# Two block layers with mixture-of-experts: expert weights spread by DMA, one convolution chunk on TensorE

## Chip, cores and metric

The kernel runs on one core of a Trainium2 chip. The metric is the device time of one execution in microseconds (us); times of several executions are given by their median. The engines are TensorE (PE, matmuls; its weight loads are PEld), VectorE (DVE), ScalarE (ACT), GpSimd (POOL) and SyncE (SP), which here issues DMA transfers alone. TensorE's clock was granted at full speed (2.4 GHz) through the whole profile.

## What is computed

Sixteen sequences of 64 tokens, 128 features, go through two layers, all in float32 at the interface. Each layer is a gated cross-attention onto a context of 64 tokens and 96 features, and a gated feed-forward. The second layer's feed-forward is a mixture of eight experts with a shared ninth; the first layer's has a depthwise convolution between two quantized linear maps.

```
x = x + tanh(g_xattn[0]) * L0_xattn(ctx, layernorm(x), mask, ...)
x = x + tanh(g_ffn[0])   * L0_ffn(layernorm(x), w1, conv_w, conv_b, w2)
x = x + tanh(g_xattn[1]) * L1_xattn(layernorm(x), ctx, Wq, Wk, Wv, Wo, bo)   # 16 heads
x = x + tanh(g_ffn[1])   * L1_ffn(layernorm(x), gate_w, w1, w2, w3, sw1, ...)

def L0_ffn(x):                       # hidden 512 = 4 chunks of 128
    h = bit_linear(x, w1)            # ternary weights, 8-bit activations
    h = silu(depthwise_conv1d(h, conv_w) + conv_b)      # 3 taps along the 64 tokens
    return bit_linear(h, w2)

def L1_ffn(x):                       # 8 experts, top 2
    scores = sigmoid(x @ gate_w.T); sel = top_k(scores + expert_bias, 2)
    s = scores where selected, 0 elsewhere
    out = silu(x @ sw1.T) * (x @ sw3.T) @ sw2.T          # shared expert
    for e in experts:
        r = x * s[e]
        out += s[e] * ((silu(r @ w1[e].T) * (r @ w3[e].T)) @ w2[e].T)
    return out
```

## The kernel before

The 1024 tokens are 8 tiles of 128 (t = 0..7), worked in two halves of 512 tokens (g = 0, 1). Nothing is left to a scheduler: each engine runs a written list of named steps (`PE`, `ACT`, `DVE`, `POOL` at the top of the file), in that order, and `PE_BANKS` says which of the eight PSUM banks each TensorE step writes. A step waits for the steps whose results it reads and, on TensorE, for the step that empties its bank; a step late in one list therefore holds all behind it on that engine. The numbers behind a name are the half or tile, and the chunk, expert or bank half. The names that matter:

- `kT1.g.c`, `v1.t.j` are the keys and values of the second attention. They depend on the loaded context alone. They are 32 TensorE steps of one 128x512 matmul each and stand between the dependent steps of the first layer, where they fill TensorE's waits.
- First attention: `lnT`, `cnT`, `qk0`, `rq` (a power on POOL, four of them), `nqk`, `qkT0`, `S0`, `exp0`, `norm0`, `P0T`, `pv0`, `y0`, `x1`. Then `stats.1`, `rstd.1`, `ln1`, `quant`, `xqT`.
- First feed-forward: `h0.g.c` is the up-projection of chunk c. For chunks in `CONV` TensorE also convolves: three matmuls instead of one, the two others over shifted tokens with weights times taps (`wtap`), and `silu0` reads the bank. For the other chunks ACT scales the bank twice (`yb`), DVE adds one tap (`conv`), POOL the other (`tap`), then `silu0`. Then `zT`, `amc`, `am2`, `s2b`, `zq`, `f0`, `x2`, and `stats.2`, `xb.1`, `rstd.2`, `xnorm.2`, `xT1`, `qT1`.
- Second attention, sixteen units u of half a tile: `S1`, `max1`, `sub1`, `exp1`, `sum1`, `rcp1`, `norm1` (POOL), `P1T`, `pv1`, `y1`, `x3`, `stats3`; per half `rstd.3`, `xnorm.3`, `xT3`.
- Experts, per half g: `gate`, `gsig`, `router` (DVE; weights `cw` of the 8 experts for each token), `cwT` (TensorE, transposes), `cwT_out` (ACT). Then for each expert e = 1..8 `cwb.g.e` spreads row e of the transposed weights to all 128 partitions, a 24-row bf16 matmul with `sel`, for which the weights were split into three bf16 parts (`cs`, `cres`). `xs.g.e` on DVE multiplies the tokens by the weight (`xs`) and the product once more (`xs2`). `G` and `U` are the two matmuls of an expert, `silu`, `hid` (DVE) and `f1` (four matmuls, 128x128, two instructions each) follow; `out` adds to the residual.

The expert part of the loop, before:

```python
i = mm(out[:, :], sel[:, e - 1, :], cwT[:, half_tokens(g)])                          # cwb, TensorE
link(dve.tensor_tensor(xs[:, i % 3, :], xT3[:, half_tokens(g)], b[:, :], ALU.mult))  # xs, DVE
done(dve.tensor_tensor(xs2[:, i % 3, :], xs[:, i % 3, :], b[:, :], ALU.mult), *step)
```

A float32 matmul is two instructions in the trace, a bf16 one is one. The buffers `xs` and `xs2` have three slots each.

Of the kernel before, what the change touches and what calls it, by code (L numbers as in the profile page):

```python
# [1 line left out]
    kT1.0.1 kT1.0.2 kT1.0.5 kT1.0.4 kT1.0.0 kT1.0.3 kT1.0.7 kT1.0.6 kT1.1.7 kT1.1.1 v1.3.0 lnT.0 v1.6.1 v1.2.1 cnT.0  # L2
    kT1.1.6 qk0.3 qk0.2 qk0.0 qk0.1 lnT.1 cnT.1 v1.5.1 kT1.1.2 qk0.4 qk0.5 qkT0.3 qkT0.2 qk0.7 qk0.6 qkT0.1 qkT0.0
    v0.2 S0.0 qkT0.4 qkT0.5 kT1.1.4 v0.3 v0.0 qkT0.6 qkT0.7 wsum v0.1 P0T.0 S0.1 P0T.1 v1.0.0 pv0.0 kT1.1.3 y0.0 P0T.2
    kT1.1.5 v1.1.1 v1.7.1 v1.5.0 v1.7.0 P0T.3 v1.0.1 pv0.1 v1.6.0 xqT.0 y0.1 h0.0.1 h0.0.0 h0.0.2 h0.0.3 v1.4.0 zT.0.1
    zT.0.3 v1.2.0 zT.0.2 zT.0.0 xqT.1 v1.4.1 h0.1.1 s2b.0 h0.1.2 h0.1.0 zT.1.2 f0.0 h0.1.3 zT.1.1 zT.1.0 zT.1.3
    kT1.1.0 v1.1.0 v1.3.1 s2b.1 xT1.0 qT1.0.5 qT1.0.0 qT1.0.2 f0.1 qT1.0.6 qT1.0.7 qT1.0.1 qT1.0.4 qT1.0.3 xT1.1 S1.1
    qT1.1.7 qT1.1.2 S1.0 qT1.1.4 qT1.1.3 qT1.1.5 qT1.1.6 S1.2 P1T.2 qT1.1.1 P1T.0 qT1.1.0 S1.3 S1.4 P1T.3 S1.5 P1T.1
    pv1.1 pv1.0 P1T.6 y1.1 P1T.7 y1.0 pv1.3 P1T.4 S1.6 P1T.5 y1.3 P1T.11 pv1.2 P1T.8 S1.7 P1T.9 P1T.10 y1.2 pv1.5
    P1T.12 pv1.4 y1.5 P1T.13 P1T.14 y1.4 xT3.0 P1T.15 pv1.6 gate.0 pv1.7 y1.6 y1.7 cwT.0 U.0.0 cwb.0.1 cwb.0.5 cwb.0.3  # L10
    cwb.0.6 cwb.0.4 G.0.0 U.0.1 G.0.1 G.0.3 U.0.3 xT3.1 cwb.0.2 f1.0.0 G.0.4 gate.1 G.0.2 U.0.4 U.0.6 U.0.2 G.1.0
    G.0.6 f1.0.1 cwT.1 cwb.0.8 f1.0.2 G.0.5 U.0.5 cwb.1.2 f1.0.3 cwb.1.4 cwb.1.1 cwb.0.7 f1.0.4 G.0.8 U.0.8 G.0.7
    U.1.1 U.0.7 G.1.1 f1.0.5 G.1.2 f1.0.6 U.1.4 f1.0.7 U.1.2 f1.0.8 cwb.1.8 cwb.1.6 f1b.0 U.1.0 G.1.4 cwb.1.5 f1.1.0
    cwb.1.3 cwb.1.7 f1.1.1 G.1.5 U.1.5 G.1.3 f1.1.2 U.1.3 G.1.8 U.1.7 f1.1.3 G.1.6 f1.1.4 U.1.6 f1.1.5 G.1.7 f1.1.6
    U.1.8 f1.1.7 f1.1.8 f1b.1
"""
ACT = """
    kT1_out.0.1 kT1_out.0.2 kT1_out.0.5 kT1_out.0.4 kT1_out.0.0 gates kT1_out.0.3 kT1_out.0.7 kT1_out.0.6 kT1_out.1.7
    kT1_out.1.1 v1_out.3.0 lnT_out.0 v1_out.6.1 v1_out.2.1 cnT_out.0 kT1_out.1.6 sq.3 sq.2 sq.0 sq.1 lnT_out.1
    cnT_out.1 v1_out.5.1 kT1_out.1.2 sq.4 sq.5 qkT0_out.2 sq.7 qkT0_out.3 qkT0_out.1 qkT0_out.0 sq.6 v0_out.2  # L20
    qkT0_out.4 exp0.0 qkT0_out.5 exp0.1 qkT0_out.6 qkT0_out.7 v0_out.1 P0T_out.0 kT1_out.1.4 v0_out.0 P0T_out.1 exp0.2
    oT0_out.0.0 oT0_out.0.1 exp0.3 v1_out.0.0 P0T_out.2 v0_out.3 kT1_out.1.5 v1_out.1.1 kT1_out.1.3 v1_out.7.1 ln1.0
    v1_out.7.0 P0T_out.3 v1_out.0.1 v1_out.5.0 oT0_out.1.1 oT0_out.1.0 v1_out.6.0 xqT_out.0 yb.0.1 yb.0.0 ln1.1
    silu0.0.1 silu0.0.3 v1_out.4.0 silu0.0.2 silu0.0.0 v1_out.2.0 xqT_out.1 v1_out.4.1 yb.1.1 silu0.1.2 yb.1.0
    silu0.1.1 silu0.1.0 silu0.1.3 kT1_out.1.0 v1_out.1.0 v1_out.3.1 xT1_out.0 qT1_out.0.5 qT1_out.0.0 qT1_out.0.2
    qT1_out.0.6 qT1_out.0.7 qT1_out.0.1 qT1_out.0.4 qT1_out.0.3 xT1_out.1 qT1_out.1.7 qT1_out.1.2 exp1.2 qT1_out.1.4
    qT1_out.1.3 exp1.0 qT1_out.1.5 qT1_out.1.6 exp1.3 P1T_out.2 exp1.1 qT1_out.1.1 P1T_out.0 qT1_out.1.0 exp1.4 exp1.6
# [11 lines left out]
    conv.1.1 amc.1.2 conv.1.0 x2.0 stats.2.0 amc.1.1 amc.1.0 amc.1.3 am2.1 xnorm.2.0 zq.1 x2.1 stats.2.1 xnorm.2.1
    max1.3 max1.2 sub1.2 sub1.3 max1.0 sub1.0 sum1.2 rcp1.2 max1.1 sum1.0 rcp1.0 sub1.1 max1.5 max1.4 sum1.3 sub1.4  # L40
    sum1.1 rcp1.3 rcp1.1 max1.6 sub1.6 max1.7 sub1.7 sum1.6 sub1.5 rcp1.6 sum1.7 max1.8 rcp1.7 max1.11 max1.9 max1.10
    sum1.4 sum1.5 sub1.11 rcp1.4 sub1.10 x3.1 x3.0 rcp1.5 sum1.11 rcp1.11 sum1.10 sub1.8 max1.13 sub1.9 sum1.8 rcp1.8
    sum1.9 x3.3 rcp1.9 rcp1.10 max1.12 stats3.0 sub1.12 stats3.3 max1.14 sum1.12 sub1.13 rcp1.12 sub1.14 sum1.13 x3.2
    rcp1.13 sum1.14 rcp1.14 stats3.2 max1.15 sub1.15 stats3.1 x3.5 sum1.15 rcp1.15 xnorm.3.0 stats3.5 x3.4 stats3.4
    router.0 x3.6 stats3.6 x3.7 stats3.7 xs.0.1 xs.0.3 xnorm.3.1 hid.0.0 hid.0.1 xs.0.4 xs.0.2 hid.0.3 xs.0.6 router.1
    hid.0.2 xs.0.5 hid.0.4 hid.0.6 hid.0.5 xs.0.8 xs.0.7 xs.1.1 hid.0.8 xs.1.2 xs.1.4 hid.0.7 hid.1.1 hid.1.2 out.0.0
    out.0.1 hid.1.0 xs.1.5 hid.1.4 xs.1.3 xs.1.7 xs.1.8 hid.1.5 hid.1.3 xs.1.6 hid.1.6 hid.1.7 hid.1.8 out.1.0 out.1.1
# [33 lines left out]

# [1090 lines left out]
```

How the kernel before makes its waits and increments, by code:

```python
        def wait(eng, semaphore, value):  # L280
            if waited.get((eng.engine, semaphore.name), 0) < value:
                waited[eng.engine, semaphore.name] = value
                eng.wait_ge(semaphore, value)
# [48 lines left out]
        @block.sync  # L332
# [26 lines left out]
                for t in tiles(g):  # L359
                    for j in range(2):
                        need(sp, "v1", t, j)
            sp.dma_start(w1[:, :, :], w1_d.rearrange("p (e d) -> p e d", d=P)).then_inc(s["in_w1"], 16)
            sp.dma_start(w3[:, :, :], w3_d.rearrange("p (e d) -> p e d", d=P)).then_inc(s["in_w3"], 16)
            out_v = out_d.rearrange("(t p) d -> p t d", p=P)
            for g in range(2):
                for k in range(2):
                    need(sp, "out", g, k)
                    sp.dma_start(out_v[:, pair(g, k), :], outb[:, pair(g, k), :]).then_inc(s["out_done"], 16)
            sp.wait_ge(s["out_done"], 64)
# [1 line left out]
        @block.gpsimd  # L371
# [3 lines left out]
            def link(ins):  # L375
                links[0] += 1
                ins.then_inc(s["pool_link"], 1)
                pool.wait_ge(s["pool_link"], links[0])
# [29 lines left out]
                    link(pool.tensor_scalar(bo0, bo0, gates[:, 0:1], None, ALU.mult))  # L409
                    done(pool.tensor_scalar(bo1, bo1, gates[:, 1:2], None, ALU.mult), *step)
                elif name == "rstd":
                    k, g = a
                    if k < 3:
                        pool.wait_ge(*at["stats", k, g])
                    else:
                        for t in tiles(g):
```

## Time and profile before

| | us |
|---|---|
| median of 3 runs | 199.94 (199.81 to 200.73) |
| the profiled execution | 200.57 |
| its span in the trace | 198.8 |
| TensorE busy | 190.4 (96%) |
| VectorE busy | 141.6 (71%) |
| ScalarE busy | 110.5 (56%) |
| GpSimd busy | 64.0 (32%) |
| DMA, mean over the span | 36 GB/s |

The span is what the trace covers, from the first instruction to the last; the execution's own time is 1.77 us more, and the median of the runs lies 0.63 us under the profiled execution. A chain of waits follows the last instruction back to what released it, step by step. The timeline of an engine gives its instructions in order of time, merged where they are alike, with the idle time before them in brackets.

### The profile page before, as it was taken

How to read it: one execution, taken by the hardware profiler on the slowest of the kernel's cores; microseconds unless marked ns; L12 is line 12 of the kernel's file. 1: busy time of each engine (PE TensorE's matmuls, PEld its weight loads, DVE VectorE, ACT ScalarE, POOL GpSimd, SP SyncE). 2: the span in 40 equal slices, each digit the busy share in tenths (PEclk: the TensorE clock that was granted, in tenths of full speed). 3: DMA queues.
4: the chain of work that ended last, by engine and by line, in shares of the span. 5: the costliest groups of instructions: out<-in, count | busy, mean ns of one | idle time of the engine just before them, and what ended most of it. 6: DMA issues, size and time to landing. Idle time of an engine off the chain costs nothing.

```text
span 198.8 us, 5182 instructions
## 1 busy us (share of the span) xinstructions
PE 190.4 (96%) x2112; PEld 126.0 (63%) x2112; DVE 141.6 (71%) x352; ACT 110.5 (56%) x225; POOL 64.0 (32%) x78
## 2 busy tenths in 40 slices
...
DMA packets 3657, 7.20 MB, mean 36 GB/s; under 512 B 369, under 2 KB 1874, under 8 KB 3634
## 3 DMA queue, kind: packets, MB, share of 16 engines
q1 hardware_dynamic: 2912, 5.82, 8.9%
...
## 4 chain that ended last, share of the span: by engine, by line
PE 80%; DVE 7%; ACT 6%; POOL 3%; issue 2%; DVEq 0%
PE bank L904 68%; PE bank L900 9%; ACT layer L529 2%; PE bank L909 2%; ACT xn L548 2%; DVE xn L651 1%; POOL rs L432 1%; DVE stats L669 1%; DVE x L748 1%; ACT L577 1%; POOL xb L451 1%; DVE x L798 1%; POOL rs L435 1%; PE bank L1031 0%; DVE conv_ws L716 0%
## 5 line engine op out<-in xcount | busy, mean ns | idle before, releaser
L638 ACT ACTIVATE yz<-bank 128x512 f32<-128x512 f32 x18 | 10.6, 597 | 36.5 <-PE bank L904 36.3
L904 PE MATMUL bank<-v,wc 128*128 128x512 f32 x64 | 30.3, 595 | 0.0
L473 POOL TENSOR_TENSOR layer<-layer,rr 128x512 f32<-128x512 f32 x16 | 16.5, 1045 | 24.4 <-DVE rr L825 24.4
L904 PEld LDWEIGHTS bank<-w,yz 128*128 128x128 f32 x144 | 18.3, 191 | 7.6 <-issue 6.5
L884 DVE TENSOR_TENSOR yz<-yz,bank 128x512 f32<-128x512 f32 x18 | 12.3, 685 | 10.8 <-PE bank L904 7.0
L904 PE MATMUL bank<-w,yz 128*128 128x128 f32 x144 | 19.9, 281 | 0.0
L904 PEld LDWEIGHTS bank<-v,wc 128*128 128x128 f32 x64 | 11.2, 191 | 9.2 <-issue 8.8
L900 PE MATMUL bank<-ident,layer 128*128 128x128 f32 x104 | 15.9, 280 | 0.7 <-POOL layer L468 0.6
L904 PE MATMUL bank<-ctxT,wc 96*128 96x512 f32 x32 | 15.3, 600 | 0.6 <-issue 0.6
L904 PE MATMUL bank<-xT,w_q 128*128 128x512 f32 x32 | 15.1, 603 | 0.7 <-issue 0.7
L904 PE MATMUL bank<-wc,ctxT 96*128 96x512 f32 x32 | 15.6, 596 | 0.0
L904 PE MATMUL bank<-w_o,layer 128*128 128x128 f32 x128 | 15.6, 277 | 0.0
L904 PEld LDWEIGHTS bank<-w_o,layer 128*128 128x128 f32 x128 | 14.8, 192 | 0.1
L900 PEld LDWEIGHTS bank<-ident,layer 128*128 128x128 f32 x104 | 11.3, 141 | 3.2 <-issue 2.1
L873 DVE TENSOR_TENSOR v<-xT,bank 128x512 f32<-128x512 f32 x16 | 10.9, 682 | 3.3 <-PE bank L904 3.3
L591 ACT ACTIVATE yz<-bank 128x512 f32<-128x512 f32 x16 | 9.5, 595 | 6.1 <-PE bank L904 5.9
L503 ACT ACTIVATE kT<-bank 128x512 f32<-128x512 f32 x16 | 9.7, 604 | 5.7 <-PE bank L904 5.7
L804 DVE TENSOR_REDUCE nm<-bank 128x8 f32<-128x512 f32 x16 | 10.5, 675 | 3.3 <-PE bank L904 3.3
L614 ACT ACTIVATE layer<-bank 128x512 f32<-128x512 f32 x16 | 8.9, 595 | 4.8 <-PE bank L904 4.8
L595 ACT ACTIVATE layer<-layer 128x512 f32<-128x512 f32 x16 | 10.1, 630 | 2.4 <-DVE layer L816 2.3
L874 DVE TENSOR_TENSOR v<-v,bank 128x512 f32<-128x512 f32 x16 | 11.0, 687 | 0.6
L816 DVE TENSOR_TENSOR layer<-bank,nm 128x512 f32<-128x512 f32 x16 | 10.8, 680 | 0.8 <-PE bank L900 0.4
...
## 6 DMA issues: line engine op xcount, KB each, us to landing
wc<-in_w_dram SPq DMA_DIRECT2D x2, 576.0 KB, 4.3
w<-in_w_dram SPq DMA_DIRECT2D x1, 576.0 KB, 3.6
...
out_dram<-xq SPq DMA_DIRECT2D x4, 128.0 KB, 1.8
...
```

Source lines behind the costliest of these rows:

```text
L473: done(pool.tensor_tensor(e, e, rr1[:, u, :].unsqueeze(2).broadcast_to([P, C1, HD]), ALU.mult), *step)
L503: done(act.activation(kT1[:, g, c, :], ps("kT1", g, c)[:, :], ACT.Copy), *step)
L591: done(act.activation(qT1[:, g, c, :], ps("qT1", g, c)[:, :], ACT.Copy), *step)
L595: done(act.activation(E1[:, u % 4, :], E1[:, u % 4, :], ACT.Exp, scale=HD**-0.5), *step)
L638: done(act.activation(sl[:, i % 3, :], ps("G", g, e)[:, :], ACT.Silu), *step)
L804: done(dve.tensor_reduce(nm1[:, u, :], grouped(ps("S1", u // 2, n=u % 2)[:, :], HD), AX.X, ALU.max, negate=True), *step)
L816: done(dve.tensor_tensor(grouped(E1[:, u % 4, :], HD), grouped(ps("S1", u // 2, n=u % 2)[:, :], HD), nm1[:, u, :].unsqueeze(2).broadcast_t ...
L873: link(dve.tensor_tensor(xs[:, i % 3, :], xT3[:, half_tokens(g)], b[:, :], ALU.mult))
L874: done(dve.tensor_tensor(xs2[:, i % 3, :], xs[:, i % 3, :], b[:, :], ALU.mult), *step)
L884: done(dve.tensor_tensor(hd[:, i % 4, :], sl[:, i % 3, :], ps("U", g, e)[:, :], ALU.mult), *step)
L900: i = pe.transpose(out[0:n_out, n * P:(n + 1) * P], src, ident[:, :])
L904: return pe.matmul(out, lhsT, rhs, start=start, stop=stop, skip_group_check=True)
```

## The change

1. **Weights to all partitions.** `cwb` is gone from TensorE. `cwT` is now a float32 transpose into 8 rows, and `sel`, `identb`, `cs`, `cres` with their memsets and casts go. For each half SP waits for `S1` of that half and `cwT_out.g`, and issues eight DMA transfers, each of which reads one row of `cwT` (one SBUF partition, 2 KB) and writes it to 128 partitions of `cwb`, which takes the place of the spent keys `kT1` (256 KB each, sixteen in all). Each has its own semaphore, and `xs.g.e` waits for it.
2. **The second product moves to POOL.** DVE's `xs` makes one product, from two SBUF operands. The new step `xs2.g.e` on POOL makes the other, also from two SBUF operands. `G` needs `xs`, `U` needs `xs2`.
3. **One chunk convolved on TensorE.** `CONV = (3,)`. Chunk 2 goes the way of chunks 0 and 1; `wtap` and the transfer `in_taps` are half as wide.
4. **Orders anew.** All four lists and `PE_BANKS` are other ones.

```diff
-CONV = (2, 3)
+CONV = (3,)
...
-        cs = sb("cs", [P, T, 24], bf16)
-        cwT = sb("cwT", [24, T * P], bf16)
+        cwT = sb("cwT", [E, T * P])
...
+        cwb = kT1
...
+            for g in range(2):
+                for t in tiles(g):
+                    need(sp, "S1", t)
+                need(sp, "cwT_out", g)
+                for e in range(1, EN):
+                    sp.dma_start(cwb[:, g, e - 1, :], cwT[e - 1:e, half_tokens(g)].unsqueeze(1).broadcast_to([1, P, HN])
+                                 ).then_inc(s[f"in_cw{g}_{e}"], 16)
...
+                elif name == "xs2":
+                    g, e = a
+                    i = g * E + e - 1
+                    need(pool, "xs", g, e)
+                    if i >= 3:
+                        need(pool, "U", (i - 3) // E, (i - 3) % E + 1)
+                    done(pool.tensor_tensor(xs2[:, i % 3, :], xs[:, i % 3, :], cwb[:, g, e - 1, :], ALU.mult), *step)
...
                     if i >= 3:
                         old = ((i - 3) // E, (i - 3) % E + 1)
                         need(dve, "G", *old)
-                        need(dve, "U", *old)
+                        need(dve, "xs2", *old)
...
-                    b = ps("cwb", g, e)
-                    link(dve.tensor_tensor(xs[:, i % 3, :], xT3[:, half_tokens(g)], b[:, :], ALU.mult))
-                    done(dve.tensor_tensor(xs2[:, i % 3, :], xs[:, i % 3, :], b[:, :], ALU.mult), *step)
+                    wait(dve, s[f"in_cw{g}_{e}"], 16)
+                    b = cwb[:, g, e - 1, :]
+                    done(dve.tensor_tensor(xs[:, i % 3, :], xT3[:, half_tokens(g)], b, ALU.mult), *step)
...
-                        i = pe.transpose(out[0:24, m * HD:(m + 1) * HD].bitcast(bf16), cs[:, t, :], identb[:, :])
-                elif name == "cwb":
-
-                    g, e = a
-                    pe.wait_ge(*at["cwT_out", g])
-                    i = mm(out[:, :], sel[:, e - 1, :], cwT[:, half_tokens(g)])
+                        i = pe.transpose(out[0:E, m * P:(m + 1) * P], cw[:, t, :], ident[:, :])
```

How the order moves, at three places. In the rows a matmul of the float32 kind is one row entry; `v,wc` are G and U of the routed experts, `xT,wc` those of the shared one, `w,yz` is f1, `w_o,layer` is y1, `layer,v` is pv1, `w,xT` is gate.

TensorE where the first half's routing weights are transposed (`identb,cs`, and now `ident,cw`), before:

```order
L904 MATMUL bank<-layer,v 64x64 x32
L904 MATMUL bank<-w,xT 128x8 x4
L904 MATMUL bank<-layer,v 64x64 x32
L904 MATMUL bank<-w_o,layer 128x128 x16
L1098 MATMUL bank<-identb,cs 24x128 x4
L904 MATMUL bank<-xT,wc 128x512
L904 MATMUL bank<-cwT,sel 128x512 x5
L904 MATMUL bank<-xT,wc 128x512
L904 MATMUL bank<-v,wc 128x512 x4
```

and after:

```order
L900 MATMUL bank<-w,xT 128x8 x4
L900 MATMUL bank<-xT,wc 128x512
L896 MATMUL bank<-ident,layer 128x128 x4
L900 MATMUL bank<-xT,wc 128x512
L900 MATMUL bank<-w_o,layer 128x128 x8
L896 MATMUL bank<-ident,layer 128x128 x4
L1093 MATMUL bank<-ident,cw 8x128 x4
L900 MATMUL bank<-w_o,layer 128x128 x8
L900 MATMUL bank<-layer,v 64x64 x32
L900 MATMUL bank<-w,yz 128x128 x4
L900 MATMUL bank<-v,wc 128x512
```

Two steps of attention (y1.5 and pv1.7) and the shared expert's f1.0.0 now stand between the transposes and the first routed matmul, G.0.1; the shared G and U have moved ahead of the transposes.

TensorE around the transposes of the second half, `xT1.1` (`ident,xn`); `xT,w_q` is qT1, `kT,yz` is S1, `w_downq,yz` is f0. Before:

```order
L904 MATMUL bank<-w_downq,yz 128x128 x16
L904 MATMUL bank<-xT,w_q 128x512 x5
L900 MATMUL bank<-ident,xn 128x128 x4
L904 MATMUL bank<-kT,yz 64x64 x32
L904 MATMUL bank<-xT,w_q 128x512 x2
```

and after:

```order
L900 MATMUL bank<-w_downq,yz 128x128 x16
L900 MATMUL bank<-xT,w_q 128x512
L900 MATMUL bank<-kT,yz 64x64 x64
L896 MATMUL bank<-ident,xn 128x128 x4
L900 MATMUL bank<-kT,yz 64x64 x64
L900 MATMUL bank<-xT,w_q 128x512 x5
```

One matmul of qT1 and two steps of S1 stand between f0.1 and xT1.1, where five of qT1 stood.

VectorE from the routing weights to the fifth product (`v<-xT,kT` is xs, `yz<-yz,bank` is hid), after the change:

```order
L854 SCALAR_TENSOR_TENSOR cw<-rank,sc 128x32
L835 SCALAR_TENSOR_TENSOR x<-bank,gates,xb 128x128
L880 TENSOR_TENSOR yz<-yz,bank 128x512
L683 BN_STATS stats<-x 128x6
L684 BN_AGGR mv<-stats 128x2
L835 SCALAR_TENSOR_TENSOR x<-bank,gates,xb 128x128
L683 BN_STATS stats<-x 128x6
L684 BN_AGGR mv<-stats 128x2
L870 TENSOR_TENSOR v<-xT,kT 128x512 x4
L835 SCALAR_TENSOR_TENSOR x<-bank,gates,xb 128x128
```

Where each weight had two products in a row, four single products now stand together, and each waits for its own transfer.

## Rows read from the trace of the kernel before

**Rows 1.** The page: busy time and share of the span, and the chain of waits.
```profile
PE 190.4 (96%) x2112; PEld 126.0 (63%) x2112; DVE 141.6 (71%) x352; ACT 110.5 (56%) x225; POOL 64.0 (32%) x78
PE 80%; DVE 7%; ACT 6%; POOL 3%; issue 2%; DVEq 0%
```

**Rows 2.** Busy us by stretch: PE, PEld, DVE, ACT, POOL; clock, DMA share, GB/s.
```profile
0.00:52.34 52.34, 49.30 (x461) 31.63 (x461) 32.00 (x101) 39.12 (x103) 33.28 (x44) 1.00 0.27 89
52.34:79.56 27.22, 26.85 (x117) 14.93 (x117) 20.99 (x56) 18.29 (x30) 9.13 (x11) 1.00 0.08 22
79.56:89.93 10.37, 8.76 (x39) 4.14 (x37) 7.20 (x21) 5.74 (x10) 2.53 (x3) 1.00 0.34 115
89.93:132.49 42.56, 42.17 (x1073) 34.85 (x1073) 36.93 (x82) 30.08 (x53) 17.76 (x18) 1.00 0.01 3
132.49:195.40 62.91, 62.91 (x426) 40.15 (x427) 43.63 (x91) 17.25 (x30) 1.26 (x2) 1.00 0.02 5
195.40:198.80 3.40, 0.44 (x4) 0.24 (x3) 0.88 (x2) 0.00 (x0) 0.00 (x0) 0.99 0.26 77
```

**Rows 3.** Groups by shape: operands, count | busy us, mean ns | idle before.
```profile
L503 ACT ACTIVATE kT<-bank 128x512 f32<-128x512 f32 x16 | 9.7, 604 | 5.7 <-PE bank L904 5.7
L874 DVE TENSOR_TENSOR v<-v,bank 128x512 f32<-128x512 f32 x16 | 11.0, 687 | 0.6
L1098 PE MATMUL bank<-identb,cs 128*24 128x128 bf16 x8 | 0.8, 221 | 0.0
```

**Rows 4.** TensorE's timeline: start, duration, operands, count, idle before in brackets.
```profile
55.47 5.26 PE L904 MATMUL bank<-lnT,yz 128*128 128x512 f32 x12
60.57 1.02 PE L904 MATMUL bank<-wc,ctxT 96*128 96x512 f32 x2
...
135.59 1.16 PE L904 MATMUL bank<-layer,v 64*64 64x64 f32 x64
136.68 3.84 PE L904 MATMUL bank<-w_o,layer 128*128 128x128 f32 x32
...
141.83 1.25 PE L904 MATMUL bank<-cwT,sel 24*128 24x512 bf16 x5
143.01 1.12 PE L904 MATMUL bank<-xT,wc 128*128 128x512 f32 x2
143.97 3.60 PE L904 MATMUL bank<-v,wc 128*128 128x512 f32 x8
...
147.94 0.39 PE L904 MATMUL bank<-cwT,sel 24*128 24x512 bf16 x1
148.25 1.16 PE L904 MATMUL bank<-w,yz 128*128 128x128 f32 x8
```

**Rows 5.** TensorE's timeline: f0.1, xT1.1 with its wait, and S1.1.
```profile
83.65 1.05 PE L904 MATMUL bank<-w_downq,yz 128*128 128x128 bf16 x16
...
89.93 0.63 PE L900 MATMUL bank<-ident,xn 128*128 128x128 f32 x4 [0.87 <-DVE xn L651]
90.49 1.16 PE L904 MATMUL bank<-kT,yz 64*64 64x64 f32 x64
```

**Rows 6.** GpSimd's timeline: a pair of bias adds early in the program.
```profile
15.97 2.51 POOL L451 TENSOR_TENSOR xb<-x,rows 128x512 f32<-128x512 f32 x2
```

**Rows 7.** VectorE's timeline: the same normalization at two times.
```profile
11.51 1.10 DVE L651 TENSOR_SCALAR xn<-x,mv,rs 128x128 f32<-128x128 f32 x4
...
15.64 3.18 DVE L651 TENSOR_SCALAR xn<-x,mv,rs 128x128 f32<-128x128 f32 x4 [0.89 <-POOL rs L435]
```

**Rows 8.** DMA issues of the page: KB each, median us from issue to landing.
```profile
w<-in_w_dram SPq DMA_DIRECT2D x1, 576.0 KB, 3.6
out_dram<-xq SPq DMA_DIRECT2D x4, 128.0 KB, 1.8
```

**Rows 9.** The page: packets of SP's queue; SP's timeline: one issue.
```profile
q1 hardware_dynamic: 2912, 5.82, 8.9%
...
79.83 0.43 SPq L363 DMA_DIRECT2D wc<-in_w_dram  x1
```

More of the change, by code:

```diff
@@ L1 @@
 PE = """
[L2 to L15, printed above, removed]
+    kT1.0.2 kT1.0.0 kT1.0.5 kT1.0.7 kT1.0.4 kT1.0.6 kT1.0.3 kT1.0.1 cnT.0 kT1.1.2 v1.7.1 lnT.0 kT1.1.1 cnT.1 qk0.1
+    qk0.0 qk0.2 qk0.3 lnT.1 v0.0 qk0.5 qk0.4 qk0.6 qkT0.1 qkT0.0 qk0.7 v1.1.0 qkT0.2 qkT0.3 kT1.1.7 S0.0 qkT0.4 qkT0.5
@@ new lines @@
+    v1.6.0 qkT0.7 v0.1 qkT0.6 kT1.1.6 v1.5.0 S0.1 P0T.0 P0T.1 wsum v1.0.0 pv0.0 v0.2 y0.0 v0.3 kT1.1.5 P0T.3 P0T.2
+    v1.0.1 pv0.1 v1.1.1 v1.2.0 v1.3.1 y0.1 xqT.0 v1.6.1 h0.0.1 h0.0.2 h0.0.3 h0.0.0 v1.3.0 kT1.1.3 kT1.1.4 xqT.1
+    v1.7.0 zT.0.1 zT.0.3 zT.0.0 zT.0.2 v1.2.1 h0.1.1 s2b.0 h0.1.0 h0.1.3 h0.1.2 f0.0 zT.1.3 v1.5.1 zT.1.0 kT1.1.0
+    zT.1.1 v1.4.1 v1.4.0 xT1.0 zT.1.2 qT1.0.1 qT1.0.5 s2b.1 qT1.0.0 qT1.0.2 qT1.0.4 qT1.0.6 qT1.0.3 f0.1 qT1.0.7 S1.1
+    S1.0 xT1.1 S1.2 S1.3 qT1.1.2 qT1.1.6 qT1.1.5 qT1.1.3 qT1.1.7 P1T.0 qT1.1.4 qT1.1.1 P1T.3 P1T.2 P1T.1 qT1.1.0 pv1.1
@@ L16 @@
+    f1b.1
 """
 ACT = """
[L18 to L27, printed above, removed]
```

106 lines of the change are left out of this document (52 added, 54 removed), and 9 rows, old and new, of the table PE_BANKS.

## The prediction, made before the changed kernel ran

> **What bounds the kernel now.** I read the page first. TensorE is busy for 190.4 of 198.8 us, and the chain of waits lies on it for 80% of the span [rows 1]. The table by stretch then shows where the missing 8.4 us are [rows 2]: TensorE idles 3.0 us before the first transposed quantized half (xqT.0, at 52.34), 0.4 us up to xT1.0 (79.56), 1.6 us up to xT1.1 (89.93), 0.4 us in the second attention, nothing in the 62.9 us after it, and 3.0 us at the end, where only the last output and its transfer remain. So TensorE's list is the bound, and most of all in the expert part: there every microsecond taken off TensorE is worth a microsecond, as long as the other engines deliver. VectorE is busy for 43.6 of those 62.9 us and for 36.9 of the 42.6 before; GpSimd for 1.3 of the 62.9, so it has room there. What has to be asked of the change is whether it takes work off TensorE, and which of TensorE's waits it opens.
>
> The sum is made on the profiled execution: its span of 198.8 us, 1.8 us around it, and the median of the runs 0.6 us below it. A span of S thus stands for a median of S + 1.1.
>
> **What leaves TensorE.** The start of one row to the start of the next is what a step costs there, since matmuls overlap [rows 4]. Five cwb take from 141.83 to 143.01, 0.24 us each; one that stands alone takes from 147.94 to 148.25, 0.31 us. Sixteen cost 3.8 to 5.0 us; nearly two thirds stand in runs, so 4.25. Two chunks convolved on TensorE take from 55.47 to 60.57, 2.55 us each; a chunk that is only projected is one 128x512 float32 matmul, which is 0.86 (four v,wc take 3.60 in all, with the last one's overlap). Chunk 2 thus gives back 1.7 us in each half, 3.35 in all. The float32 transposes of the weights are dearer: four of such a kind take 0.6 us [rows 5] where eight bf16 ones were busy for 0.8 [rows 3], so about 0.3 more for the eight. TensorE's work goes from 190.4 to 190.4 - 4.25 - 3.35 + 0.3 = **183.1 us**. If it idled as before, the span would be 183.1 + 8.4 = 191.5.
>
> **What goes elsewhere.** VectorE loses the second product, 11.0 us [rows 3], and the splitting of the weights; it gains the tap of two chunks. GpSimd gains sixteen products of two full SBUF operands. The nearest row is xb, also two SBUF operands of 128x512: 2.51 us for two [rows 6], 1.26 each, so 20 us, in a stretch where it was idle. One expert costs TensorE G, U and f1: 0.86 + 0.86 + 1.0 = 2.7 us (f1 is the w,yz row, less its overlap) [rows 4]. GpSimd needs 1.3 of them, and VectorE 0.69 for xs and as much for hid. Neither is a bound by throughput. None of the terms below is throughput, then; they are places where TensorE waits.
>
> **Front, to xqT.0.** Of the 32 steps of keys and values, 22 now stand ahead of xqT.0 where there were 26, and y0.1 has moved ahead of it. TensorE's work there falls from 49.3 to 49.3 - 3.5 + 0.9 = 46.7 us. These steps covered a serial chain (four rq powers on GpSimd, exp0, wquant, stats, ln1, quant). The new order starts that chain sooner: eight kT1, cnT, two fillers and lnT precede the first qk0, some two fillers fewer. Walked through with the durations of before, the chain lets TensorE arrive at xqT.0 about 1.7 us sooner, not 2.6, so the idle time grows from 3.0 to 3.9: 50.6 us. Bounds: 49.7 (nothing more idle) and 52.5 (the chain does not move).
>
> **First feed-forward, xqT.0 to xT1.0.** Four fillers more (+3.5), the convolution less (-3.35), y0.1, zT.1.2 and s2b.1 no longer in it (-1.9): 26.85 becomes 25.1 us of work. Chunk 2 now takes two more ScalarE copies, a VectorE tap and a GpSimd tap; TensorE has four fillers ahead of zT.0.1 to cover them, and I find it waiting some tenths at each of the zT. I take 1.2 us of idle time instead of 0.4: 26.3 us; bounds 25.5 and 29.
>
> **xT1.0 to xT1.1.** This is where the new order looks worst. From the end of f0.1 (84.7) to xT1.1 (89.93) before, 5.2 us pass [rows 5], all of it a chain: x2.1 on VectorE, stats.2.1, xb.1.1 on GpSimd (it stands ahead of rstd.2.1 in its list), the power, xnorm.2.1. Five qT1 covered 4.5 of it, and 0.9 was idle. In the new order one qT1 and two S1 (1.16 each with the overlap) cover 0.9 + 2.2 = 3.1. So TensorE waits 2.1 us for the same chain. With 0.4 us at zT.1.2, which waits for the last tap of chunk 2, the stretch is 8.76 + 2.2 (the S1) + 1.0 (zT.1.2, s2b.1) + 2.5 = 14.4 us. Bound below: 1.5 less, if f0.1 itself comes late and the chain has started beside it.
>
> **Attention, experts and end.** TensorE's work was 42.2 + 62.9 + 0.4 = 105.5 us [rows 2]. Two S1 are already done (-2.2), cwb is gone (-4.25), the transposes cost 0.3: 99.4. Idle before: 0.4 and 3.0 at the end; I take 0.6 and 3.0.
>
> New waits arise with the first routed expert. Behind cwT.0 stand y1.5, pv1.7 and f1.0.0, 1.8 + 1.1 + 0.95 = 3.8 us of cover (two y1 take 3.84 with the overlap, a pv1 goes from 135.59 to 136.68 [rows 4]), then G.0.1. In that time ScalarE copies the weights (0.6 [rows 3]), SP issues (0.43 each [rows 9]), the first 256 KB land, and VectorE makes xs (0.7). For the landing there are two rows [rows 8]: 128 KB to memory in 1.8 us, 576 KB in 3.6. On the line between them 256 KB take 2.3; the ends give 1.8 and 3.6. The sum is 0.6 + 2.3 + 0.7 and some 0.2 of semaphores: 3.8, just covered; 1.3 us late at the far end. The next transfers follow 0.4 us (issue) to 1.0 us (4 ns per KB, the slope of that line) after one another, against 2.7 us that TensorE takes for an expert. I take 0.4 us. While SP waits for cwT_out, nothing but the output transfers stands behind it in its queue, and these come much later. On VectorE four xs stand in a row, so x3.7 and hid wait behind any late one.
>
> GpSimd then makes xs2.0.1, .2 and .3, 1.3 us each, and U.0.3 is the first to want them: it comes 3.8 + 0.9 (G) + 1.8 (y1.7) + 0.9 (G) = 7.4 us after cwT.0, while xs2.0.3 is ready at about 3.8 + 3 x 1.3 = 7.7, if nothing holds GpSimd. That something may hold it is shown by two normalizations: four tiles took 1.10 us at 11.51, and 3.18 us at 15.64, when GpSimd ran xb, two SBUF operands, from 15.97 to 18.48 [rows 6, 7]. The two engines do not run freely beside each other. The Trainium skill says (SBUF — State Buffer, Who interferes with whom) that VectorE with two SBUF inputs and a GpSimd instruction that reads SBUF exclude each other for the whole instruction; those rows agree for one kind of VectorE instruction, and the new xs and xs2 are the pair that the page names. With exclusion, one or two xs go between the xs2, and U.0.3 comes 1 to 2 us late. I take 1.1, so 1.5 us for the start of the experts; the later ones are staggered, and 2.7 us per expert holds 0.7 + 1.3 even one after the other.
>
> **Sum.** 50.6 + 26.3 + 14.4 + 99.4 + 0.6 + 1.5 + 3.0 = 195.8 us of span: 183.1 of work and 12.7 idle. Median: 195.8 + 1.8 - 0.6 = **197.0 us**, 1.5% below 199.94. The saving on TensorE is 7.3 us, and 4.3 of it come back as waits.
>
> **Rivals.**
> *The order covers everything.* If TensorE idles no more than before, the span is 191.5 and the median 192.6. For it: before, a written order left 0.4 us in 105 us of attention and experts [rows 2]. Against: the count at xT1.1.
> *VectorE and GpSimd hold each other up all through the experts.* If each of the sixteen xs waits out a whole xs2, VectorE needs 0.69 + 1.27 + 0.69 = 2.65 us per expert, as much as TensorE, and everything else on its list (router, normalization at 1.1 to 3.2) shows on TensorE: some 4.5 us instead of my 1.5. Span 198.8 and more, median about 200. It decides once more than half of the xs are held.
> *The transfers are served one packet after another, slower than before.* All 128 packets of a transfer read one SBUF partition. SP's queue moved 2912 packets in 8.9% of sixteen engines' time [rows 9]: 0.089 x 16 x 198.8 / 2912 = 97 ns each. Sixteen at a time, 128 packets are 0.8 us; one at a time they are 12.4. Eight then take 99 us, and the second half cannot start before the first has ended, since router.1 stands behind xs.0.8 on VectorE. With cwT.0 at 136: 136 + 2 + 99, 4 for router.1 and cwT.1, 2 + 99, 5 for the last expert: 347 us. TensorE hides up to 2.7 us per transfer, so it decides above that. For it: every packet has the same source. Against: nothing that the trace shows; but every read of rows 9 had its source in memory, and the one SBUF source, the output's [rows 8], is spread over all partitions, so no row speaks on it directly. The Trainium skill (SBUF — State Buffer, Door 1: The DMA port swizzle) says that eight partitions share one port of 27.2 GB/s; by that, as an estimate, a transfer takes 9.6 us, and the kernel about 303. I hold it as a real chance, and the time would be far outside the range.
>
> **Chances.** The forecast, 195 to 199: 0.47. Full cover, 192 to 195: 0.12. Engines held up, 199 to 204: 0.19, most of it within 0.5% of before. Serial transfers, 220 and up: 0.20. Something else: 0.02. The range of 192 to 204 leaves out two in ten. A difference of 0.5% (198.9 to 200.9) is about what a measurement of this kernel can tell from no change. Faster by more: 0.57; within: 0.14; slower by more: 0.29.
>
> **What would show it.** TensorE's busy time 183, with 16 DMA rows of 256 KB from cwT landing in 2 to 3 us; a wait of about 2 us of PE for DVE xn at xT1.1; waits of PE for POOL v (xs2) of 1 to 2 us in the expert part; xs on VectorE spread from 0.7 us upwards where GpSimd works. I am wrong if the landing times grow by several us from one transfer to the next (serial), if PE waits for POOL again and again (held up), or if the wait at xT1.1 is missing.

## The result, and the profile after

| | before | after |
|---|---|---|
| median of the runs, us | 200.25 (199.81 to 200.73) | 322.82 (321.26 to 323.26) |
| span of the profiled execution | 198.8 | 320.8 |
| TensorE busy | 190.4 | 201.9 |

The changed kernel takes 1.611 times as long, 95% interval 1.603 to 1.618. The forecast was 197.0; the time lies far outside its range of 192 to 204, and inside the rival of serial transfers. Here and below a median is over all executions of a kernel, while its ratio leaves out those more than 1.5% above its fastest.

The page of the changed kernel: busy time, granted clock and bytes in 40 slices of 8 us, SP's queue, the chain of waits by engine, two groups (busy us, mean ns of one, idle time before them and its releaser), and the issues of the new transfers.

```profile
PE 201.9 (63%) x2088; PEld 132.0 (41%) x2088; DVE 132.3 (41%) x330; ACT 111.3 (35%) x229; POOL 80.2 (25%) x90
...
PEclk9999999998999999995755555779665585567599
...
GB/s 242 306 0 3 4 1 76 0 0 144 5 5 1 4 4 2 4 14 27 28 27 29 35 27 27 28 24 9 27 28 27 27 35 27 28 27 26 36 0 33
...
q1 hardware_dynamic: 5216, 9.81, 46.4%
...
PE 30%; SPq 28%; DMA 20%; DVE 9%; POOL 6%; issue 4%; ACT 2%; DVEq 0%
...
L900 PE MATMUL bank<-v,wc 128*128 128x512 f32 x64 | 44.5, 811 | 94.6 <-DVE v L870 94.6
L870 DVE TENSOR_TENSOR v<-xT,kT 128x512 f32<-128x512 f32 x16 | 10.9, 691 | 134.5 <-DMA kT<-cwT 134.3
...
kT<-cwT SPq DMA_DIRECT2D x16, 256.0 KB, 32.0
```

Read the groups first: TensorE idles 94.6 us ahead of the routed matmuls and waits there for VectorE's xs; VectorE's xs in turn idles 134.3 us for the transfers `kT<-cwT`. Nearly half of the chain is SP's queue and DMA, of which [rows 1] shows nothing. The transfers land 32 us after their issue in the median, where [rows 8] had 1.8 and 3.6. The line of bytes shows how: from the slice in which they begin it stands mostly at 27 to 28 GB/s, with one gap between the two halves. Of SP's queue, 2304 more packets [rows 9] took 0.464 x 16 x 320.8 - 0.089 x 16 x 198.8 = 2099 us, 0.9 us each in place of 0.1.

VectorE's timeline of the changed kernel, the first xs (start, duration, idle before in brackets), and SP's timeline, the issues of the two halves:

```profile
151.66 0.69 DVE L870 TENSOR_TENSOR v<-xT,kT 128x512 f32<-128x512 f32 x1 [9.88 <-DMA kT<-cwT]
161.22 0.69 DVE L870 TENSOR_TENSOR v<-xT,kT 128x512 f32<-128x512 f32 x1 [8.86 <-DMA kT<-cwT]
170.84 0.69 DVE L870 TENSOR_TENSOR v<-xT,kT 128x512 f32<-128x512 f32 x1 [8.93 <-DMA kT<-cwT]
```

```profile
139.77 55.32 SPq L369 DMA_DIRECT2D kT<-cwT  x8
...
221.24 55.41 SPq L369 DMA_DIRECT2D kT<-cwT  x8
```

Each xs starts when its transfer lands, 9.6 us after the one before: 256 KB in 9.6 us are 27.3 GB/s. SP stands in its sixteen issues for 55.3 + 55.4 = 110.7 us, 6.9 each; it had needed 0.43 for one [rows 9]. Between the two halves it waits for cwT.1 and its copy.

Busy us by stretch of the changed kernel, the columns of [rows 2]:

```profile
50.00:76.00 26.00, 25.41 (x100) 12.66 (x100) 19.26 (x48) 21.33 (x36) 11.18 (x13) 1.00 0.07 23
76.00:92.00 16.00, 13.19 (x172) 8.13 (x172) 10.90 (x31) 7.75 (x12) 3.02 (x4) 0.89 0.21 76
92.00:130.00 38.00, 36.09 (x972) 29.52 (x972) 32.74 (x76) 26.19 (x49) 15.63 (x16) 1.00 0.01 3
130.00:140.00 10.00, 9.54 (x75) 8.04 (x71) 8.87 (x22) 6.50 (x11) 2.09 (x2) 1.00 0.01 2
140.00:220.00 80.00, 29.17 (x159) 16.59 (x158) 13.82 (x31) 5.84 (x11) 10.10 (x9) 0.64 0.82 27
236.00:310.00 74.00, 26.23 (x90) 16.49 (x90) 9.90 (x16) 3.48 (x6) 8.83 (x7) 0.64 0.74 27
```

Up to 140 us it is a kernel like the one before; the time is lost behind that, in two batches of eight transfers. The stages of the span: cwT.0 at 138.5; the copy and the first issue 1.3; eight landings up to 216.3, 76.5; router.1 (it stands behind xs.0.8 on VectorE), cwT.1, the copy and the issue at 221.24, 4.9; eight landings up to 299.1, 77.9; and 21.7 to the end.

The last 21.7 us are a consequence of the written order. In VectorE's list xs.1.8 stands ahead of hid.1.2, both `out.0` and all later hid, and its transfer lands last. TensorE's timeline of the changed kernel around it:

```profile
288.29 1.02 PE L900 MATMUL bank<-v,wc 128*128 128x512 f32 x2
300.64 2.05 PE L900 MATMUL bank<-w,yz 128*128 128x128 f32 x8 [11.33 <-DVE yz L880]
302.48 1.91 PE L900 MATMUL bank<-v,wc 128*128 128x512 f32 x2
```

It waits 11.3 us for a hid whose inputs were long there, and finds 17 us of matmuls queued up.

### The profile page after: what moved, and what is told of

The parts are those of the page before. It is cut to its first block, busy times and chain, and to the rows that moved or that the text cites. A ratio compares the mean times of both kernels' runs of the same rounds, so it can differ in the third digit from the quotient of the medians.

```text
span 320.8 us, 5148 instructions
## 1 busy us (share of the span) xinstructions
PE 201.9 (63%) x2088; PEld 132.0 (41%) x2088; DVE 132.3 (41%) x330; ACT 111.3 (35%) x229; POOL 80.2 (25%) x90
## 3 DMA queue, kind: packets, MB, share of 16 engines
q10 hardware_dynamic: 722, 1.06, 1.1%
## 4 chain that ended last, share of the span: by engine, by line
PE 30%; SPq 28%; DMA 20%; DVE 9%; POOL 6%; issue 4%; ACT 2%; DVEq 0%
SPq L369 28%; PE bank L900 24%; DMA kT<-cwT 20%; PE bank L896 4%; POOL rq L439 2%; POOL yz L458 2%; PE bank L905 1%; ACT xn L551 1%; DVE xn L653 1%; POOL xb L447 1%; DVE yz L790 1%; POOL rs L431 1%; POOL rs L428 1%; DVE stats L671 1%; DVE x L750 0%
## 5 line engine op out<-in xcount | busy, mean ns | idle before, releaser
L900 PE MATMUL bank<-v,wc 128*128 128x512 f32 x64 | 44.5, 811 | 94.6 <-DVE v L870 94.6
L870 DVE TENSOR_TENSOR v<-xT,kT 128x512 f32<-128x512 f32 x16 | 10.9, 691 | 134.5 <-DMA kT<-cwT 134.3
L900 PEld LDWEIGHTS bank<-v,wc 128*128 128x128 f32 x64 | 14.0, 253 | 108.8 <-issue 82.9
L466 POOL TENSOR_TENSOR v<-v,kT 128x512 f32<-128x512 f32 x16 | 20.2, 1268 | 142.9 <-DVE v L870 128.8
L900 PEld LDWEIGHTS bank<-w,yz 128*128 128x128 f32 x144 | 22.1, 223 | 21.3 <-DVE yz L880 14.0
L900 PE MATMUL bank<-w,yz 128*128 128x128 f32 x144 | 22.7, 309 | 11.3 <-DVE yz L880 11.3
L900 PE MATMUL bank<-w_o,layer 128*128 128x128 f32 x128 | 16.9, 286 | 0.3 <-issue 0.3
L900 PEld LDWEIGHTS bank<-w_o,layer 128*128 128x128 f32 x128 | 16.1, 201 | 2.1 <-issue 2.0
L896 PE MATMUL bank<-ident,layer 128*128 128x128 f32 x104 | 14.8, 277 | 0.8 <-DVE layer L735 0.7
L653 DVE TENSOR_SCALAR xn<-x,mv,rs 128x128 f32<-128x128 f32 x24 | 10.1, 483 | 3.3 <-POOL rs L431 3.3
```

The source lines that it names most:

```text
L466: done(pool.tensor_tensor(xs2[:, i % 3, :], xs[:, i % 3, :], cwb[:, g, e - 1, :], ALU.mult), *step)
L653: return dve.tensor_scalar(dst[:, t, :], src[:, t, :], mv[:, k, t, 0:1], rs[:, k + 1, t:t + 1], ALU.subtract, ALU.mult)
L870: done(dve.tensor_tensor(xs[:, i % 3, :], xT3[:, half_tokens(g)], b, ALU.mult), *step)
L896: i = pe.transpose(out[0:n_out, n * P:(n + 1) * P], src, ident[:, :])
L900: return pe.matmul(out, lhsT, rhs, start=start, stop=stop, skip_group_check=True)
```

## The experiments

Four things could have made the transfers slow: the port of the source (theory A: neighbouring partitions share it), the one source partition itself (B), transfers from SBUF to SBUF as such (C), and their number of packets. Later runs ask what the rest of the change is worth. Every ratio is against the kernel before, run on the same chip (medians 200.6 to 200.9). e2, e3, e4 and e5 were executed once each.

### Where the source lies: e1, e3, e4

All three put sixteen copies of the eight weights side by side on VectorE ahead of the transposes (one more copy there, 0.43 us), so that the transposed weights fill 128 partitions. In e1 and e4 the copies of an expert lie eight partitions apart, in e3 beside each other.

```diff
 e1: sixteen source partitions, 8 apart
+cwT[e - 1:P:E, half_tokens(g)].unsqueeze(1).broadcast_to([16, P // 16, HN])
 e4: four source partitions, 8 apart
+cwT[e - 1:4 * E:E, half_tokens(g)].unsqueeze(1).broadcast_to([4, P // 4, HN])
 e3: four source partitions, side by side
+cwT[16 * e - 16:16 * e - 12, half_tokens(g)].unsqueeze(1).broadcast_to([4, P // 4, HN])
```

> The changed kernel, but the routing weights are copied 16 times ahead of the transposes, so that each expert's row lies in 16 partitions, 8 apart, and each of them is read 8 times by the transfer. The bytes and the number of packets of a transfer are the same. Theory A (a small group of neighbouring partitions has one way out for DMA reads, of about 27 GB/s: 256 KB in 9.6 us): these 16 partitions lie in 8 such groups, so a transfer takes 1.2 us after the one before, the first lands 2 to 2.5 us after its issue, and the kernel is near the prediction, 197 to 199 us with 0.5 us for the copy. Theory B (many packets that read one and the same partition are served one after another, whatever the group): 8 readers per partition, 0.6 us per transfer, the same kernel time. Theory C (packets from SBUF to SBUF are slow whatever their source): 9.6 us per transfer, 323 us.

> As the run with copies, but each expert's 16 copies lie in neighbouring partitions, and the transfer reads 4 of them (partitions 0 to 3, 16 to 19, ...), each 32 times. Theory A: the four lie in one group, so 9.6 us per transfer and about 323 us. Theory B: 32 readers per partition instead of 128, 2.4 us per transfer, the kernel below 215 us.

> The twin of the run before: the transfer reads 4 copies again, each 32 times, but they are 8 partitions apart (0, 8, 16, 24 for the first expert). Theory A: four groups, 2.4 us per transfer, the kernel 197 to 215 us. Theory B: 2.4 us too. If it takes 9.6 us, neither the group nor the partition is the cause but the number of sources.

Measured: e1 203.27 us (200.86 to 205.98; ratio 1.009, 1.005 to 1.012), e3 284.94, e4 218.84; the landings of e1 are some 1.3 us apart. The totals that theory A gave were all missed: 197 to 199 for e1, 323 for e3, 197 to 215 for e4. VectorE's timeline of e3, first xs:

```profile
152.40 0.69 DVE L876 TENSOR_TENSOR v<-xT,kT 128x512 f32<-128x512 f32 x1 [10.28 <-DMA kT<-cwT]
161.93 0.69 DVE L876 TENSOR_TENSOR v<-xT,kT 128x512 f32<-128x512 f32 x1 [8.83 <-DMA kT<-cwT]
170.10 0.69 DVE L876 TENSOR_TENSOR v<-xT,kT 128x512 f32<-128x512 f32 x1 [7.49 <-DMA kT<-cwT]
```

and of e4:

```profile
144.28 0.69 DVE L876 TENSOR_TENSOR v<-xT,kT 128x512 f32<-128x512 f32 x1 [2.70 <-DMA kT<-cwT]
146.75 0.69 DVE L876 TENSOR_TENSOR v<-xT,kT 128x512 f32<-128x512 f32 x1 [1.78 <-DMA kT<-cwT]
149.33 0.69 DVE L876 TENSOR_TENSOR v<-xT,kT 128x512 f32<-128x512 f32 x1 [1.88 <-DMA kT<-cwT]
```

e3 and e4 move the same bytes in the same packets, from four partitions each; they differ only in which four. Side by side the second landing follows 9.5 us after the first, as with one partition; eight apart it is 2.6. So neither the single partition (B) nor SBUF as a source (C) is slow: the neighbours share the way out (A). What was tried are four neighbours; how far such a group reaches the runs don't show. Later transfers of e3 follow closer, the fourth xs 5.6 us after the third. There the rows of the next expert lie sixteen partitions on; two transfers that overlap, each with a way out of its own, would explain it, but no run shows that apart. The page of e1 adds its bytes in slices of 5.1 us, and the landing time:

```profile
GB/s 174 340 313 32 0 3 2 3 3 2 64 55 0 0 0 32 203 0 5 3 2 3 3 3 3 6 0 3 130 218 68 0 0 151 222 41 51 0 0 55
...
kT<-cwT SPq DMA_DIRECT2D x16, 256.0 KB, 4.9
```

Its profiled execution was the longest of ten. Sixteen partitions 8 apart gave twice the rate of four, not four times; the expectation had put them into eight groups, 1.2 us a transfer, and 1.3 fits that. e1 brought some 120 of the 123 us back, and still isn't as fast as the kernel before.

### Half the bytes: e5

```diff
-        cwT = sb("cwT", [E, T * P])
+        cwT = sb("cwT", [E, T * P], bf16)
```

> The changed kernel with the token weights kept as bf16 (rounded, so the outputs differ a little): the same 16 transfers, each from one partition to all 128 with the same number of packets, but of 1,024 bytes, 128 KB instead of 256 KB. Theory A (the source partition's port gives out 27 GB/s): 4.8 us between landings. The first eight run from about 142 to 181 us, the second eight follow a second router step and run from about 184 to 223; with the 10 us of work behind the last one the time is 232 to 238 us. Rival (what costs is the number of packets that read one partition, 9.6 us whatever their size): still 9.6 us between landings and 320 us.

Measured: 249.69 us. VectorE's timeline, the second to fourth xs:

```profile
150.20 0.69 DVE L871 TENSOR_TENSOR v<-xT,kT 128x512 f32<-128x512 f32 x1 [5.05 <-DMA kT<-cwT]
155.00 0.69 DVE L871 TENSOR_TENSOR v<-xT,kT 128x512 f32<-128x512 f32 x1 [4.10 <-DMA kT<-cwT]
159.75 0.69 DVE L871 TENSOR_TENSOR v<-xT,kT 128x512 f32<-128x512 f32 x1 [4.06 <-DMA kT<-cwT]
```

The distance is 4.8 us, as theory A had it: bytes set it, not packets. The total was missed by 12 us. I had put 3 us between the last landing of the first half and the first issue of the second, at 184; that issue came at 190.65, and the first xs of that half at 197.62, with 7.3 us idle ahead of it. And I had 10 us of work behind the last landing, where the written order makes some 19: xs.1.8 is at 228.88, the span ends at 248.0.

### No transfers at all: e2, e7

e2 is the changed kernel with the eight issues of each half left out; xs and xs2 multiply by what the buffer happens to hold, so the weighting is not computed. e7 is e2 with xs2 on VectorE, as steps of its own.

> The changed kernel without the sixteen transfers: xs and xs2 multiply by the old keys that lie in the same place, so the experts' part of the output is not the reference's. It shows the rest of the change alone. By the terms of my sum: 195.8 less 0.4 for the landing, a span of 195 to 196, PE's wait for xnorm at xT1.1 2.1 us as in the changed kernel, a wait of PE for xs2 of about 1 us. If VectorE and GpSimd hold each other up all through the experts: span 199 or more, and many xs over 1 us long.

> The kernel with no transfers of e2 (token weights replaced by old keys in the buffer), and the second multiplication by them (xs2) on VectorE instead of GpSimd. Theory (VectorE and GpSimd hold each other up when both run tensor_tensor on 128 x 512 elements in SBUF): every xs and xs2 on VectorE takes 0.69 us, the 1.3 us wait of TensorE for the first xs2 falls to under 0.5, and the time is 196.2 to 197.5 us against 197.9. Rival (the long ones were slow for another reason, such as their operands): xs still takes 1.06 us in the mean, and the added 16 instructions on VectorE cost, 198.5 to 200.

Measured: e2 197.94 us, span 196.2; e7 197.61 (196.97 to 198.33; ratio 0.985, 0.980 to 0.990). Groups of e2 (xs2 on GpSimd, then xs on VectorE), and its waits of TensorE (us in all, times, longest):

```profile
L463 POOL TENSOR_TENSOR v<-v,kT 128x512 f32<-128x512 f32 x16 | 22.7, 1436 | 24.5 <-DVE v L869 12.5 <-PE bank L899 11.9
L869 DVE TENSOR_TENSOR v<-xT,kT 128x512 f32<-128x512 f32 x16 | 16.3, 1056 | 2.8 <-POOL v L463 2.3 <-ACT cwT L626 0.3
```

```profile
PE bank L895 <- DVE xn L650: 3.8, 2, 2.1
PE bank L899 <- issue: 2.9, 5, 1.6
PE bank L899 <- POOL v L463: 1.3, 1, 1.3
```

Groups of e7, xs2 and xs both on VectorE:

```profile
L869 DVE TENSOR_TENSOR v<-v,kT 128x512 f32<-128x512 f32 x16 | 11.0, 691 | 3.0 <-PE bank L899 2.5
L862 DVE TENSOR_TENSOR v<-xT,kT 128x512 f32<-128x512 f32 x16 | 10.8, 685 | 0.6 <-ACT cwT L619 0.3
```

With GpSimd beside it an xs takes 1.06 us in the mean and an xs2 1.44; with GpSimd out of it xs takes 0.69, every time, and in the changed kernel, where the transfers kept the two apart, they took 0.69 and 1.27. So the two do hold each other up. The second rival's price was too high, though: TensorE waited once for xs2, 1.3 us, and e2's one execution, with GpSimd at work, lies within the four of e7, with 16 more instructions on VectorE. GpSimd had room, but moving xs2 there gained nothing that these runs can tell. e7 came a little above the 196.2 to 197.5 that I had for it.

### What remains of the transfers: e8, e14, e11

e8 is e1 with xs2 on VectorE. e14 is e8 with the issues in the order in which TensorE takes the experts. e11 is e14 with weights rounded to bf16, half the bytes.

```diff
-                for e in range(1, EN):
+                for e in (1, 2, 3, 4, 6, 7, 5, 8) if g == 0 else (1, 2, 3, 4, 6, 5, 8, 7):
```

> The kernel with transfers from sixteen copies of each weight row (e1) and xs2 on VectorE. By the same theory the 1.2 us wait for the first xs2 on GpSimd goes and xs comes back to 0.69 us, while the first landing stays 3.2 us behind its copy: 201 to 202.5 us against 203.3 for e1 (and 200.6 before). Rival (transfers bound that stage, 1.3 us each): no change, 203 to 204 us.

> e8 (weights in full precision) with the transfers issued in the order in which TensorE takes the experts, the half of e11 that leaves the outputs as they are. e11 took 2.2 us off e8; if the order did it (expert 6 no longer stands behind expert 5): 200.5 to 201.5. If the bytes did it: 202.3 to 203.

> The best that I can make of the transfers: e8 with the token weights rounded to bf16 (half the bytes, outputs differ a little) and the transfers issued in the order in which TensorE takes the experts. If port time is what is left of the 5 us between e8 and the kernel with no transfers: waits of TensorE for xs fall from 4.0 to under 2 us and the time to 200 to 201 us. Rival (SyncE's time to issue, 1.1 us for each transfer, sets their distance): landings stay 1.1 to 1.3 us apart, 201.5 to 202.5 us.

Measured: e8 202.79 us (ratio 1.011, 1.006 to 1.016; expected 201 to 202.5), e14 202.28 (1.007, 1.005 to 1.010), e11 200.61 (198.43 to 203.05; 0.995, 0.991 to 0.999). TensorE's waits, first e14:

```profile
PE bank L906 <- DVE v L869: 3.4, 4, 1.3
```

then e11:

```profile
PE bank L907 <- DVE v L870: 1.3, 1, 1.3
```

So it is the bytes and not the order: e14's waits for xs are 3.4 us against e8's 4.0, e11's 1.3. The page of e11 lists its transfers at 2.4 us from issue to landing, e14's at 4.8. e11 is the one version with transfers that isn't slower than the kernel before. Its ratio is 0.5% below 1, with an interval that nearly reaches 1, and its median over all executions only 0.2 us below, so a gain can hardly be told from none; and it pays with rounded weights. At full precision none came as low.

### The chunk by itself: e6, e9, e10, e12, e13

These keep the weights on TensorE and take only `CONV = (3,)`. e6 keeps the order of before, with chunk 2's new steps put in. e9 has the changed kernel's lists up to the last qT1 of the first half, and those of before behind it; e10 keeps the changed lists further, to S1.4. e12 and e13 are e9 and e10 with GpSimd's constants in another order:

```diff
-    consts1 consts2 consts0 rstd.0.0 rstd.0.1 biases ... tap.0.2 ...
+    consts0 consts1 rstd.0.0 rstd.0.1 biases ... tap.0.2 consts2 ...
```

> The kernel before with the second part of the change alone: TensorE convolves one chunk of the feed-forward instead of two, ScalarE, VectorE and GpSimd take the other (order of the kernel before, the new steps put behind those of chunk 0); the weights still go out on TensorE. By the prediction's sum: TensorE loses 3.35 us of work in the stage from xqT.0 to the first query transposes, and at most 1 us of it comes back as a wait on the longer vector chain: 197.3 to 198.5 us against 200.6. Rival (the chain there was as long as the work, so the work only turns into waits): 200 to 201 us. If the part loses outright (chunk 2's chain of activation, convolution and tap ends after the first transposes need it): over 201.5.

> The two parts of the change taken apart at another place: the kernel before with one chunk convolved on TensorE, as in e6, but with the changed kernel's own order of all four engines up to the last query transposes of group 0 (qT1.0.7), and from there the order of the kernel before, weights on TensorE. S1.1 and S1.0 are put ahead of xT1.1, as the changed kernel has them. My reading of e2 (xT3.0 at 129.9 us against 132.5 before, and 66.3 us from there to the end in both) is that all that the change can gain lies in this front part, and that e6 lost by its order (waits of 2.4 and 2.2 us for ScalarE and VectorE): 198.0 to 199.0 us, faster than both kernels. Rival (one chunk less on TensorE can't be hidden by the vector engines in any order): 200.5 us or more.

> As e9, with the changed kernel's order kept further, to S1.4 and the first pv1.1 of the second attention (100 scores, transposes and exponentials more), and the order of the kernel before from there. If the gain of e2 at xT3.0 comes in part from the order of the attention: 197.3 to 198.2 us, below e9. Rival (all of it is the chunk): as e9 to 0.3 us.

> e9 with GpSimd's constants in another order: the identity first and the long selector constants (about 5 us on GpSimd) behind the taps of group 0. In e9 TensorE waited 2.9 us for the identity and xT1.0 came at 82.6 us against 77.4 in e2, which has no selector constants. If that is all that ailed e9: xT1.0 at 77.4 to 78 us, 5 us less in all, 200.5 to 202.5. Since xT1.1 to the end took e9 109.4 us and the kernel before 108.9 with two score steps more in it, I expect 201.5, no gain over before. Rival (the chunk on the vector engines gives its 3.4 us once the start is free): 198 to 199.

> e10 with the same change to GpSimd's constants. e10 was 2.1 us faster than e9, so the changed kernel's order of the attention carries that much: 199 to 200.5 us, at or just below before. Rival (the start was hidden by other work, so nothing comes back): 204 to 206.

Measured: e6 204.13 us (ratio 1.014, 1.006 to 1.022), e9 207.65 (1.033, 1.029 to 1.037), e10 205.56 (1.022, 1.018 to 1.027), e12 203.89 (1.014, 1.011 to 1.018), e13 203.32 (1.012, 1.008 to 1.016). All five intervals lie above 1, that of e9 alone wholly above 1.02. My expectations held only in part (the direction of e12 and e13 from e9 and e10, by 3.8 and 2.2 us instead of 5), and the gains of e6, e9 and e10 did not come. TensorE's waits in e6, and its stretch from 52 to 80 us:

```profile
PE bank L901 <- ACT yz L578: 2.4, 1, 2.4
PE bank L905 <- DVE yz L791: 2.2, 1, 2.2
...
52.00:80.00 28.00, 23.34 (x94) 13.47 (x93) 19.67 (x49) 18.77 (x32) 11.04 (x13) 0.88 0.07 22
```

and in e9:

```profile
PE bank L901 <- DVE xn L652: 3.7, 3, 1.7
PE bank L905 <- POOL minus_half L388: 2.9, 1, 2.9
```

In e6 TensorE waits 2.4 us for chunk 2's activation (zT) and 2.2 for zq: the longer chain has no cover there. These 4.6 us, less the 3.4 of convolution, are only part of its loss: xT1.0 comes 4.6 us later than before (84.1 for 79.6), since the granted clock is 0.88 in this stretch, where it was 1.00 before [rows 2]. The one execution of e6 with a clock of 1.00 throughout took 202.36 us, 1.5 above the kernel before. In e9 it waits at the very start, since the changed kernel's list puts `consts2` ahead of the identity matrix. That costs nothing where `consts2` is one memset and one select; with the selector for TensorE's cwb in it, it keeps GpSimd for 6 us. I had carried an order over to a kernel in which one of its steps costs some ten times as much. e13, free of that, gives a fairer account. TensorE's timeline of e13, xT1.0 and xT1.1:

```profile
78.17 0.63 PE L901 MATMUL bank<-ident,xn 128*128 128x128 f32 x4 [1.68 <-DVE xn L652]
...
93.94 0.66 PE L901 MATMUL bank<-ident,xn 128*128 128x128 f32 x4 [2.13 <-DVE xn L652]
```

and its stretch from 76 to 92 us, with a clock of 0.89:

```profile
76.00:92.00 16.00, 13.83 (x174) 7.66 (x172) 11.22 (x29) 8.15 (x13) 2.99 (x4) 0.89 0.22 75
```

xT1.1 comes at 93.9 us; before it was 89.9 [rows 5], with two score steps (2.1 us) fewer ahead of it. In e2, with the clock whole, it is 91.5, so the chunk and the new front order had brought 89.9 + 2.1 - 91.5 = 0.5 us. The convolution took 3.4 us off TensorE there, and all but 0.5 came back as waits. e13 is 2.5 us behind e2 there: 0.8 us by xT1.0, a wait for VectorE at s2b that e2 has not, beside the late constants, and 1.7 us in the stretch of clock 0.89. The changed kernel had that clock too, and came to xT1.1 at 92.8. Two of e13's six executions had a clock of 1.00 throughout, and took 201.80 and 201.85 us, still 1.0 above the kernel before; with the constants elsewhere as well it would be about level, which was not tried.

## Why the prediction was wrong

**The step that failed** is the landing time. It priced 256 KB at 2.3 us, on a line between a transfer out of all 128 partitions and one out of memory [rows 8], and took 0.4 to 1.0 us between landings. Measured were 9.6 us for each, one after another. The line joined two rows that had no term for what mattered, which source the bytes come from; the text said that no row spoke on it, and then gave the rows' price 0.78 of the chances. The ends of 1.8 and 3.6 us were bounds of the size, not of the unknown. That one number, sixteen times, with what followed from it in the written order, is nearly the whole miss: without the transfers the kernel took 197.9 us (e2).

**The rival** that named it had 0.20. Its own price of 12.4 us per transfer, one packet at a time, was too high, as was its 347 us. The changed kernel's landings stand 9.6 us apart, and e3 and e4 show a group of partitions and not one partition behind it. The Trainium skill (SBUF — State Buffer, Door 1: The DMA port swizzle) gives eight partitions one port of 27.2 GB/s, four neighbours and the four that lie 32 further on; by that rule, 9.6 us, the trace agrees. Partitions 0 to 3 and 4 to 7 thus lie at two ports, and no run here shows where one group of neighbours ends. The 303 us worked out from it fell short of the span of 320.8 for reasons of the sum, not of the rule: the tail of 21.7 us that the written order makes of a late xs.1.8 was put at 5, and cwT.0 came 2.5 us later than assumed.

**The other terms** can be read from e2, which has all of the change but the transfers:

| | predicted | e2 | |
|---|---|---|---|
| TensorE's work | 183.1 | 182.0 | |
| to xqT.0 | 50.6 | 49.8 | |
| xqT.0 to xT1.0 | 26.3 | 27.6 | waits 1.7 us at xT1.0 for xn, which I had not seen |
| xT1.0 to xT1.1 | 14.4 | 14.1 | wait at xT1.1: 2.1 predicted, 2.1 measured |
| from xT1.1 on | 104.5 | 104.7 | wait for xs2: 1.1 predicted, 1.3 measured; 0.4 of the 104.5 stood for a landing, which e2 has not |
| span | 195.8 | 196.2 | |

So the saving of TensorE's work, the shrinking cover at xT1.1 and the exclusion between VectorE and GpSimd were sized about rightly, and would have given a kernel of 197.9 us. They were the smaller part of the question. The stretch from xqT.0 to xT1.0 was 1.3 us too low, with a wait in another place than foreseen.

**The two rivals on the cheap side** went as follows. Full cover (192.6) was wrong: e2 idles 14.2 us, not 8.4. VectorE and GpSimd hold each other up, xs 1.06 us in the mean, but it costs 1.3 us once and not 4.5.
